# Splitting an excite, moving a block sum ahead of normalise, and re-ordering requests, head and end in an fp32 conv block kernel

## The chip, the cores and the metric

One core of a Trainium2 chip. The metric is the time of one execution on the device in microseconds (us), median of three runs.

## What is computed

`x` is (16, 768, 32, 32) in fp32. Layer 0 normalises x over 32 channel groups, applies three 768 by 768 products over the channels with a layer norm and an exact gelu behind the first two, and adds the result to x. Layer 1 normalises again, takes the mean over each image, gates the channels and adds:

```python
x = x + _L0_conv_ref(_gn(x), W1, b1, g1, beta1, W2, b2, g2, beta2, W3, b3)
# L0: h = gelu(ln(h @ W1.T + b1)); h = gelu(ln(h @ W2.T + b2)); h = h @ W3.T + b3
x = x + _L1_conv_ref(_gn(x), LW, Lb)
# L1: v * hardsigmoid(mean_hw(v) @ LW.T + Lb)
```

## The kernel before

Channels lie on 128 partitions, six per partition ("planes" `o` or `t`), an image has two tiles of 512 tokens. A block is three planes of one tile; four blocks make an image. The images go in eight pairs (a and b; `q` is the pair, `im` the image). Each pair has six jobs, by `role` r: 0 and 1 are W1 of a and b, 2 and 3 W2, 4 and 5 W3. Roles 0 to 3 are "fast": a Strassen-like form with 7 steps on blocks, sums of blocks (`t_sum`) as operands and sums of products (`add`) as results; roles 4 and 5 have 8 plain steps. A step is 27 matmuls of 128x512: each fp32 product is three in fp32r (hi by hi, lo by hi, hi by lo).

Every engine has a list written out by hand, job by job and step by step (k), and waits on semaphores; nothing re-orders it.

- PE (`step`): before step k it waits for the weight chunk, the operand (`op_ready`), and in `bank_free` for the PSUM bank: step 4 for add(n, 0), step 7 for add(n, 1), step 1 of the next job for add(n, 2), step 5 and 6 for `copy_out`. Between planes it runs the small sums: the layer norm variance row (L571), the group means of x (L577) and y (L583), and turns of W2 and W3 (L598).
- ScalarE: `high` (L727, the hi part of an operand), `copy_out` (L704, product plus bias into the target block), `square` (L717), `ln_var` (L735, the variance row), `gelu` (L743), `prep` (L751, group norm of x), `excite` (L758, gain and shift of a finished image, one plane of both tiles per instruction) and, on its own queue, the stores of the finished image (L762).
- VectorE: `low` (L998, lo part), `t_sum` (L1024), `add` (L1033, the "block sum"), `square_sum` (L1047), `normalise` (L1058), the residual `x1` (L1072), statistics (`y_stats` L1081, `x_stats` L1089 from planes in `xs`, `x_stats_here` L1098), `gn_mean_x` (L1108), `squeeze` (L1150, one row of LW times the means), `gate` (L1157 to L1166).
- GpSimd: the reciprocal roots (L966 to L974). SyncE (SP): loads, and for a layer norm the turn of the variance row (L436), the store of the roots (L441) and their spread to all partitions (L449).

A job's operands come through the previous layer's chain: the layer norm of job n - 1 (normalise, gelu of its four blocks) runs during job n on VectorE and ScalarE, and job n + 1 reads its blocks. In role 5 the statistics of the next pair's image b come from planes loaded to `xs` (L398), two buffers: plane t waits for x_stats(t - 2). `XS_LOAD` says in which step SP asks for them. `spread_means` (L453, L458) spreads an image's means for `squeeze`. At the end the last image's means go through a diagonal product on PE (L686) into PSUM, six products on VectorE (L1477) read them there, and SP stores twelve blocks (L553).

Of the kernel before, what the change touches and what calls it, by code (L numbers as in the profile page):

```python
# [14 lines left out]
T = C // P  # L15
# [130 lines left out]
W2_TURN = {(0, 7, 1): (0, 1), (1, 1, 0): (2, 3), (1, 3, 2): (4, 5), (1, 4, 1): (6, 7), (1, 5, 1): (8, 9),  # L146
# [6 lines left out]
STAGES = 4  # L153
N_W2 = 3 * FAST
# [3 lines left out]
XS_LOAD = {(4, 8): (0,), (5, 1): (1,), (5, 4): (2,), (5, 5): (3,), (5, 7): (4, 5)}  # L158


def program(nc, x, W1, b1, g1, beta1, W2, b2, g2, beta2, W3, b3, LW, Lb, out):
# [9 lines left out]
    with ctx:  # L171
# [145 lines left out]
        mean_made = sem("mean_made")  # L317
        rstd_ready = sem("rstd_ready")
# [52 lines left out]
        def _(sp):  # L371
# [184 lines left out]
            sp.wait_ge(end_stored, 16 * T * TILES)  # L556

        @code.tensor
        def _(pe):
# [107 lines left out]
            for tc in range(T):  # L667
                wait(pe, wsum_ready, tc - W_ROWS + 1)
                for o in range(T):
                    mm = nc.tensor.transpose(wt_row(tc)[:, o * P:(o + 1) * P], rows(W1_RAW)[:, o, tc:C:T], ident[:])  # L670
                mm.then_inc(wt_ready, 1)
            for m in range(2):
# [3 lines left out]
            gx_sum(0, 0)  # L676
            gx_sum(0, 1)
# [13 lines left out]
        def _(act):  # L691
# [129 lines left out]
            def job_fast(n):  # L821
                q, r = n // 6, role(n)
                late = n > 0 and fast(n - 1)
                for k in range(1, FAST + 1):
# [11 lines left out]
                    if k == 2:  # L836
# [28 lines left out]
                    if k == 6:  # L865
# [5 lines left out]
                        if r == 0 and q > 0:  # L871
                            prep(2 * q + 1, 3)
                    if k == 7:
# [10 lines left out]
                        if n == 0:  # L884
                            prep(1, 3)
                    weights(n, k)

            def job_plain(n):
                q, r = n // 6, role(n)
                nxt = q + 1 < PAIRS  # L890
                for k in range(1, PLAIN + 1):
# [23 lines left out]
                    if r == 5 and k == 6:  # L915
                        excite(2 * q, 0)
# [4 lines left out]
                    if r == 5 and k == 7:  # L921
                        excite(2 * q, 1)
# [3 lines left out]
            for tc in range(HALF + 1):  # L926
                take_row(tc)
            high_w1(0)
            for tc in range(HALF + 1, T):
                take_row(tc)  # L930
            high_w1(1)
            prep(0, 0)
            high(0, 0)
            high(0, 1)
# [59 lines left out]
        def _(dve):  # L994
# [254 lines left out]
            def job_first():  # L1249
# [3 lines left out]
                low(n, 2)  # L1253
                s_sum1(2, "S3", "W11", "W21", ALU.subtract)
# [27 lines left out]
            def job_fast(n):  # L1282
# [3 lines left out]
                for k in range(1, FAST + 1):  # L1286
# [59 lines left out]
            def job_plain(n):  # L1346
# [3 lines left out]
                for k in range(1, PLAIN + 1):  # L1350
# [38 lines left out]
                    if k == 6:  # L1389
# [3 lines left out]
                        else:  # L1393
                            squeeze(im, 4, 6)
# [3 lines left out]
                        if r == 5 and nxt:  # L1398
                            x_stats(q, 2)
# [19 lines left out]

            centre1(0)  # L1420
            x_stats_here(0, 0)
            centre1(1)
            centre1(2)
            x_stats_here(0, 1)
            centre1(3)
            low_w1(0)
            dve.wait_ge(vec_loaded, 8 * 16)
            for m in range(2):
                nc.vector.reduce_sum(wmean[:, 8 + m:9 + m], bias[m], AX.X).then_inc(bstep, 1)
            centre1(4)  # L1430
            x_stats_here(0, 2)
            centre1(5)
            for m in range(2):
# [5 lines left out]
            x_stats_here(0, 3)  # L1439
            gn_mean_x(0)  # L1440
            s_sum1(0, "S1", "W21", "W22", ALU.add)
            low_w1(1)
            gn_spread(0, 0)
            gn_var(0, 0)
            s_sum1(1, "S2", "S1", "W11", ALU.subtract)
            gn_shift(0)
            for i in range(1, 4):
                prep0(i)
            low(0, 0)
# [3 lines left out]
            t_sum(0, 3)  # L1453
# [18 lines left out]
            dve.wait_ge(mean_made, 1)  # L1472
            dve.wait_ge(end_loaded, 16)
            spread = products[:].rearrange("p a b -> p (a b)")[:, 0:C].rearrange("p (t j) -> p t j", t=T)
# [6 lines left out]
            for o in range(HALF):  # L1481
# [26 lines left out]
```

## Time and profile before

| | us |
|---|---|
| median of three runs | 2399.71 (2398.74 to 2402.67) |
| the profiled execution | 2401.93, its span 2400.2 |
| PE busy | 2292.6 (96%) |
| VectorE busy | 1856.8 (77%) |
| ScalarE busy | 1371.5 (57%) |
| DMA, mean of 16 engines | 232 GB/s |

Busy time of PE is an average over stages; what counts is where it waits, and for whom. Starts are microseconds from the start of the span. Line numbers are the kernel's.

### The profile page before, as it was taken

Reading aid. Unit: us, or ns where it says so; the run is one execution under the profiler, and the core shown is the slowest. Engines: PE = TensorE matmul, PEld = TensorE weight load, DVE = VectorE, ACT = ScalarE, POOL = GpSimd, SP = SyncE. Lnnn points to the kernel's source line nnn. Section 1 sums busy time; section 2 is a strip of 40 time slices with the busy share of each in tenths; the row PEclk is TensorE's granted clock in tenths of the full one; section 3 lists DMA queues with packets and bytes.
Section 4 is the critical chain, followed back from the end, with each engine's and each line's share of the span. In section 5 each row is a group of like instructions: output and inputs, shape, how many; then the busy total and the mean of one; then the engine's idle time right before and its main releaser. Section 6 shows DMA issues by size and latency. Waiting matters only on the chain.

```text
span 2400.2 us, 26315 instructions
## 1 busy us (share of the span) xinstructions
PE 2292.6 (96%) x9876; PEld 1823.3 (76%) x9876; DVE 1856.8 (77%) x2208; ACT 1371.5 (57%) x1480; POOL 107.1 (4%) x108
## 2 busy tenths in 40 slices
PE   5879999999999999999999999999999999999995
PEld 4668787777877777777887778777787777877784
DVE  7888678787787878786878768787678787787755
ACT  4667535764367724776356753577535774377721
POOL 0000000000000000000000000000000000000000
PEclk8989999999999999999999999999999999999998
DMA  6687757657577657765587465956757766577642
GB/s 233 217 296 247 261 182 294 232 205 278 173 264 252 245 196 260 249 247 200 195 302 257 176 217 196 343 195 217 266 186 286 242 224 250 205 268 262 221 147 105
DMA packets 175086, 557.55 MB, mean 232 GB/s; under 512 B 32496, under 2 KB 40944, under 8 KB 141680
## 3 DMA queue, kind: packets, MB, share of 16 engines
q1 hardware_dynamic: 149808, 508.65, 59.1%
q10 hardware_dynamic: 25152, 47.21, 5.5%
q8 instruction: 79, 1.29, 0.2%
q14 instruction: 47, 0.39, 0.1%
HBM read 483.94 MB, written 71.74 MB: 232 GB/s over the span
## 4 chain that ended last, share of the span: by engine, by line
PE 47%; issue 32%; DVE 9%; DMA 6%; ACT 3%; POOL 2%; SPq 0%; ACTq 0%; POOLq 0%; DVEq 0%
PE products L657 16%; PE products L659 15%; PE products L660 15%; DMA xs<-in_x 3%; DMA bc<-r_dram 2%; DVE grp L1058 2%; POOL scal L966 1%; PE small L571 1%; DMA r_dram<-scal 1%; DVE grp L1072 1%; DVE a_lo L998 1%; DVE ystat L1081 1%; DVE grp L1024 1%; ACT grp L704 1%; ACT a_hi L727 1%
## 5 line engine op out<-in xcount | busy, mean ns | idle before, releaser
L657 PE MATMUL products<-a_hi,wr 128*128 128x512 f32 x3168 | 1254.8, 396 | 40.2 <-DVE grp L1033 20.2
L659 PE MATMUL products<-a_hi,wr 128*128 128x512 f32 x3168 | 1238.4, 391 | 0.0
L660 PE MATMUL products<-a_lo,wr 128*128 128x512 f32 x3168 | 1237.0, 390 | 0.0
L657 PEld LDWEIGHTS products<-a_hi,wr 128*128 128x128 f32 x3168 | 597.9, 189 | 227.5 <-issue 95.8
L998 DVE TENSOR_TENSOR a_lo<-grp,a_hi 128x1536 fp32r<-128x1536 f32 x288 | 505.3, 1754 | 317.3 <-ACT a_hi L727 310.0
L727 ACT ACTIVATE a_hi<-grp 128x1536 fp32r<-128x1536 f32 x288 | 426.8, 1484 | 512.0 <-DVE grp L1024 278.0
L660 PEld LDWEIGHTS products<-a_lo,wr 128*128 128x128 f32 x3168 | 597.4, 189 | 126.4
L659 PEld LDWEIGHTS products<-a_hi,wr 128*128 128x128 f32 x3168 | 597.9, 189 | 118.5
L743 ACT ACTIVATE grp<-grp,vec 128x512 f32<-128x512 f32 x384 | 284.2, 804 | 191.7 <-DVE grp L1058 191.6
L1058 DVE TENSOR_TENSOR grp<-grp,bc 128x1536 f32<-128x1536 f32 x128 | 220.9, 1751 | 70.6 <-DMA bc<-r_dram 70.5
L704 ACT ACTIVATE grp<-products,vec 128x512 f32<-128x512 f32 x384 | 235.0, 679 | 2.3 <-PE products L660 2.0
L1024 DVE TENSOR_TENSOR grp<-grp 128x1536 f32<-128x1536 f32 x128 | 224.3, 1752 | 4.4 <-DVE sqsum L1047 3.2
L717 ACT ACTIVATE sq<-grp 128x1536 f32<-128x1536 f32 x128 | 189.2, 1478 | 44.2 <-DVE grp L1033 44.1
L1047 DVE TENSOR_TENSOR sqsum<-sqsum,sq 128x512 f32<-128x512 f32 x256 | 176.7, 690 | 9.9 <-ACT sq L717 3.3
L1033 DVE TENSOR_TENSOR grp<-products,grp 128x1536 f32<-128x1536 f32 x96 | 168.0, 1750 | 4.6 <-PE products L660 4.1
L966 POOL TENSOR_TENSOR scal<-scal 128x4 f32<-128x4 f32 x64 | 86.3, 1348 | 1424.2 <-DMA scal<-bc 1424.2
L1072 DVE SCALAR_TENSOR_TENSOR grp<-products,vec,grp 128x512 f32<-128x512 f32 x192 | 131.7, 741 | 21.4 <-PE products L660 21.2
L758 ACT ACTIVATE grp<-grp,scal 128x1024 f32<-128x1024 f32 x90 | 105.0, 1230 | 61.8 <-DVE scal L1166 59.5
L735 ACT ACTIVATE bc<-small,scal 1x512 f32<-1x512 f32 x64 | 43.1, 673 | 139.0 <-PE small L571 131.5
L1081 DVE BATCH_NORM_STATS2 ystat<-grp 128x6 f32<-128x512 f32 x192 | 119.7, 679 | 0.0
L751 ACT ACTIVATE grp<-grp,scal 128x1536 f32<-128x1536 f32 x61 | 99.1, 1672 | 12.5 <-DVE scal L1135 12.5
L1089 DVE BATCH_NORM_STATS2 xstat<-xs 128x6 f32<-128x512 f32 x84 | 53.8, 682 | 29.7 <-DMA xs<-in_x 29.7
(100 smaller groups left out, 564.3 us busy)
## 6 DMA issues: line engine op xcount, KB each, us to landing
wr<-w_dram SPq DMA_DIRECT2D x249, 1152.0 KB, 8.7
grp<-in_x SPq DMA_DIRECT2D x64, 768.0 KB, 12.9
grp<-in_x SPq DMA_DIRECT2D x32, 1536.0 KB, 13.4
out<-grp ACTq DMA_DIRECT2D x60, 768.0 KB, 7.4
xs<-in_x SPq DMA_DIRECT2D x42, 512.0 KB, 8.5
bc<-r_dram SPq DMA_DIRECT2D x64, 256.0 KB, 5.1
xs<-in_L_conv_W SPq DMA_DIRECT2D x35, 384.0 KB, 14.5
sq<-in_L_conv_W SPq DMA_DIRECT2D x32, 384.0 KB, 12.7
```

Source lines behind the costliest of these rows:

```text
L657: nc.tensor.matmul(acc, hi, a_hi[:, a, c, :], start=(fresh and c == 0), stop=False, skip_group_check=True)
L659: nc.tensor.matmul(acc, lo, a_hi[:, a, c, :], start=False, stop=False, skip_group_check=True)
L660: mm = nc.tensor.matmul(acc, hi, a_lo[:, a, c, :], start=False, stop=(c == HALF - 1), skip_group_check=True)
L704: nc.scalar.activation(dst[:, o, :], products[:, HALF * banks(n, k) + o, :], ACT.Identity, bias=bias[layer][:, c:c + 1], scale=1.0).then_i ...
L717: nc.scalar.activation(sq[:, no % 2], block(target(n), i), ACT.Square).then_inc(sq_ready, 1)
L727: nc.scalar.activation(a_hi[:, m % OPS], operand(n, j), ACT.Copy).then_inc(hi_ready, 1)
L743: g = nc.scalar.activation(t[:, o, :], t[:, o, :], ACT.Gelu, bias=bet[layer][:, c:c + 1], scale=gam[layer][:, c:c + 1])
L998: nc.vector.tensor_tensor(a_lo[:, m % OPS], operand(n, j), a_hi[:, m % OPS].bitcast(F32), ALU.subtract) \
L1024: nc.vector.tensor_tensor(*args, ALU.subtract).then_inc(t_made, 1)
L1033: nc.vector.tensor_tensor(t, products[:, HALF * g:HALF * (g + 1), :], t, ALU.add).then_inc(add_ready, 1)
L1047: op = nc.vector.tensor_tensor(total, a, b, ALU.add)
L1058: nc.vector.tensor_tensor(t, t, bc[:, tile, :].unsqueeze(1).to_broadcast([P, HALF, TOK]), ALU.mult) \
```

## The change

Six edits. (1) `excite` of image b takes a range of planes: in role 1 planes 0 and 1 in step 3, plane 2 and the store of half 0 in step 4 behind gelu 0, plane 3 in step 6, plane 4 in step 7; in role 2 plane 5 and the store of half 1 in step 2 behind the first variance row. (2) In roles 1 and 2 from job 7 on, VectorE runs add(n, 1) before normalise 1 and 2, and low(n+1, 0) stands before normalise 3. (3) x planes 2, 3 and 4 are asked for one step earlier, and x_stats(q, 2) stands ahead of squeeze and gate in role 5. (4) Turns 2 and 3 of W2 stand two planes later. (5) In the head the statistics of x come first, and the sums of W1 later. (6) At the end ScalarE copies the means out of PSUM into contiguous columns of `xs`, the products read them there, VectorE excites four planes and ScalarE two, and each stores its planes from its own queue (VectorE's by SP), one DMA per plane.

```diff
-W2_TURN = {(0, 7, 1): (0, 1), (1, 1, 0): (2, 3), ...
+W2_TURN = {(0, 7, 1): (0, 1), (1, 1, 2): (2, 3), ...
+END_DVE = 4
-XS_LOAD = {(4, 8): (0,), (5, 1): (1,), (5, 4): (2,), (5, 5): (3,), (5, 7): (4, 5)}
+XS_LOAD = {(4, 8): (0,), (5, 1): (1,), (5, 3): (2,), (5, 4): (3,), (5, 6): (4,), (5, 7): (5,)}
 # sync, end
-            for o in range(T):
-                if o < HALF:
-                    sp.wait_ge(out_ready, T * (B - 1) + o + 1)
-                else:
-                    sp.wait_ge(out2_ready, o - HALF + 1)
-                for tile in range(TILES):
-                    sp.dma_start(out_v[B - 1, :, o:o + 1, tile * TOK:(tile + 1) * TOK],
-                                 grp[:, place(PAIRS - 1, "Yb"), tile, o:o + 1, :]).then_inc(end_stored, 16)
+            for o in range(END_DVE):
+                sp.wait_ge(out_ready, T * (B - 1) + o + 1)
+                sp.dma_start(out_v[B - 1, :, o, :].rearrange("p (a n) -> p a n", a=TILES),
+                             grp[:, place(PAIRS - 1, "Yb"), :, o, :]).then_inc(end_stored, 16)
 # tensor, head: gx_sum(0, 0) and gx_sum(0, 1) ahead of the two bias sums
 # scalar
-            def excite(im, half):
+            def excite(im, first, end):
                 g = place(im // 2, "Yb" if im % 2 else "Ya")
                 act.wait_ge(gate_ready, im + 1)
-                for o in range(HALF * half, HALF * (half + 1)):
+                for o in range(first, end):
...
-                act.wait_ge(out_ready, T * im + HALF * (half + 1))
+                if end % HALF:
+                    return
+                half = end // HALF - 1
+                act.wait_ge(out_ready, T * im + end)
                 for tile in range(TILES):
...
                         if r == 2 and q > 0:            # k == 2, behind ln_var(n - 1, 0)
-                            excite(2 * q - 1, 1)
+                            excite(2 * q - 1, 5, 6)
                         if r == 1 and q > 0:            # k == 3, behind square(n, 0)
-                            excite(2 * q - 1, 0)
+                            excite(2 * q - 1, 0, 2)
+                        if r == 1 and q > 0:            # k == 4, behind gelu(n - 1, 0)
+                            excite(2 * q - 1, 2, 3)
+                        if r == 1 and q > 0:            # k == 6, behind gelu(n - 1, 2)
+                            excite(2 * q - 1, 3, 4)
+                        if r == 1 and q > 0:            # k == 7, behind square(n, 2)
+                            excite(2 * q - 1, 4, 5)
 # scalar, head: all six take_row, high_w1(0), prep(0, 0), high(0, 0), high_w1(1), high(0, 1)
 # scalar, end
+            act.wait_ge(mean_made, 1)
+            act.wait_ge(xstat_ready, 12 * B)
+            nc.scalar.activation(xs[:, 0:C].rearrange("p (j t) -> p t j", t=T),
+                                 products[:].rearrange("p a b -> p (a b)")[:, 0:C].rearrange("p (t j) -> p t j", t=T),
+                                 ACT.Copy).then_inc(mean_copied, 1)
             act.wait_ge(gate_ready, B)
-            for o in range(HALF, T):
+            for o in range(END_DVE, T):
...
+                act.wait_ge(out2_ready, o - END_DVE + 1)
+                act.dma_start(out_v[B - 1, :, o, :].rearrange("p (a n) -> p a n", a=TILES), t).then_inc(end_stored, 16)
 # vector, job_fast
                     if k == 5:
                         low(n, 6)
-                        if late:
+                        if late and (r == 3 or n <= W3_JOB):
                             normalise(n - 1, 1)
                             normalise(n - 1, 2)
                     if k == 6:
                         add(n, 1)
+                        if r in (1, 2) and n > W3_JOB:
+                            normalise(n - 1, 1)
+                            normalise(n - 1, 2)
+                        low(n + 1, 0)
                         if late:
                             normalise(n - 1, 3)
-                        low(n + 1, 0)
 # vector, job_plain, role 5, k == 6: x_stats(q, 2) from behind low(n + 1, 0) to ahead of squeeze(im, 4, 6)
 # vector, head: x_stats_here(0, i) ahead of centre1(i), gn_mean_x(0) ahead of centre1(3), low_w1(0) and (1),
 # s_sum1(0), s_sum1(1) and t_sum(0, 3) behind; the corrected biases behind prep0
 # vector, end
-            dve.wait_ge(mean_made, 1)
+            dve.wait_ge(mean_copied, 1)
...
-                row = lw_all[:, r, :].rearrange("p (j t) -> p t j", t=T)
-                nc.vector.scalar_tensor_tensor(out=row, in0=row, scalar=1.0, in1=spread, op0=ALU.mult, op1=ALU.mult,
+                row = lw_all[:, r, :]
+                nc.vector.scalar_tensor_tensor(out=row, in0=row, scalar=1.0, in1=xs[:, 0:C], op0=ALU.mult, op1=ALU.mult,
```

## Rows read from the trace of the kernel before

**Rows 1.** The page's groups: line, engine, operation; busy, mean ns, idle before.

```profile
L727 ACT ACTIVATE a_hi<-grp 128x1536 fp32r<-128x1536 f32 x288 | 426.8, 1484 | 512.0 <-DVE grp L1024 278.0
```

**Rows 2.** The waits of PE: us in total, times, longest.

```profile
PE products L657 <- DVE grp L1033: 20.2, 15, 3.0
...
PE turn L598 <- ACT grp L787: 9.9, 3, 6.5
...
PE products L657 <- DVE grp L1072: 3.7, 4, 2.0
```

**Rows 3.** Timeline of ScalarE, pair 6, roles 1 and 2: start, us, what.

```profile
1864.26 3.49 ACT L758 ACTIVATE grp<-grp,scal 128x1024 f32<-128x1024 f32 x3
...
1871.90 2.22 ACT L743 ACTIVATE grp<-grp,vec 128x512 f32<-128x512 f32 x3
...
1903.05 0.66 ACT L735 ACTIVATE bc<-small,scal 1x512 f32<-1x512 f32 x1
...
1907.14 0.92 ACTq L762 DMA_DIRECT2D out<-grp  x2
```

**Rows 4.** Timeline of VectorE, the same two jobs.

```profile
1868.27 1.76 DVE L1058 TENSOR_TENSOR grp<-grp,bc 128x1536 f32<-128x1536 f32 x1 [1.84 <-DMA bc<-r_dram]
...
1877.27 1.76 DVE L998 TENSOR_TENSOR a_lo<-grp,a_hi 128x1536 fp32r<-128x1536 f32 x1 [3.86 <-ACT a_hi L727]
1878.95 3.42 DVE L1058 TENSOR_TENSOR grp<-grp,bc 128x1536 f32<-128x1536 f32 x2
1882.28 1.75 DVE L1033 TENSOR_TENSOR grp<-products,grp 128x1536 f32<-128x1536 f32 x1
...
1887.29 1.75 DVE L1033 TENSOR_TENSOR grp<-products,grp 128x1536 f32<-128x1536 f32 x1
...
1916.95 1.76 DVE L1058 TENSOR_TENSOR grp<-grp,bc 128x1536 f32<-128x1536 f32 x1 [3.25 <-DMA bc<-r_dram]
...
1924.10 1.76 DVE L998 TENSOR_TENSOR a_lo<-grp,a_hi 128x1536 fp32r<-128x1536 f32 x1 [2.40 <-ACT a_hi L727]
```

**Rows 5.** Timeline of PE, first matmuls of a step behind a wait.

```profile
495.05 0.47 PE L657 MATMUL products<-a_hi,wr 128*128 128x512 f32 x1 [2.08 <-DVE grp L1033]
...
1884.18 0.47 PE L657 MATMUL products<-a_hi,wr 128*128 128x512 f32 x1 [0.61 <-DVE grp L1033]
```

**Rows 6.** DMA queues, 1910 to 1911 us: packets, MB, share of 16 engines.

```profile
q10 hardware_dynamic: 164, 0.33, 107.7%
```

**Rows 7.** Windows: stretch, busy us (count) per engine, PE clock, DMA share, GB/s.

```profile
480.00:500.00 20.00, 17.92 (x73) 14.35 (x72) 16.48 (x11) 14.05 (x18) 0.00 (x0) 0.91 0.73 286
...
2340.00:2360.00 20.00, 20.00 (x89) 16.54 (x89) 11.20 (x26) 5.82 (x6) 0.00 (x0) 1.00 0.19 70
```

**Rows 8.** Pair 2, role 5: timelines of SP, VectorE, PE; landing of `xs`.

```profile
901.15 0.43 SPq L453 DMA_DIRECT2D m_dram<-scal  x1
...
924.36 6.21 SPq L398 DMA_DIRECT2D xs<-in_x  x2
...
902.59 1.28 DVE L1089 BATCH_NORM_STATS2 xstat<-xs 128x6 f32<-128x512 f32 x2
...
908.84 0.96 DVE L1150 SCALAR_TENSOR_TENSOR sq<-sq,m_all 128x768 f32<-128x768 f32 x1 [0.64 <-DMA m_all<-m_dram]
...
934.26 1.29 DVE L1089 BATCH_NORM_STATS2 xstat<-xs 128x6 f32<-128x512 f32 x2 [4.06 <-DMA xs<-in_x]
...
941.25 0.35 PE L577 MATMUL small<-scal,gmean 128*128 128x1 f32 x2 [0.52 <-DVE scal L1108]
...
DMA to landing us min/median/max: 3.7/6.8/15.6
```

**Rows 9.** Groups by line and form: busy, mean ns, idle before.

```profile
L1150 DVE SCALAR_TENSOR_TENSOR xs<-xs,m_all 128x768 f32<-128x768 f32 x35 | 32.3, 954 | 1.5 <-DMA m_all<-m_dram 1.4
...
L1477 DVE SCALAR_TENSOR_TENSOR grp<-grp,products 128x768 f32<-128x768 f32 x6 | 8.5, 1490 | 3.0 <-PE products L686 3.0
...
L767 ACT ACTIVATE grp<-products 128x768 f32<-128x768 f32 x6 | 4.8, 806 | 5.4 <-PE products L670 5.4
```

More of the change, by code:

```diff
@@ L145 @@
 W2_PIECES = ["W11", "W12", "W22", "S1", "S3", "S2", "S4"]
-W2_TURN = {(0, 7, 1): (0, 1), (1, 1, 0): (2, 3), (1, 3, 2): (4, 5), (1, 4, 1): (6, 7), (1, 5, 1): (8, 9),
+W2_TURN = {(0, 7, 1): (0, 1), (1, 1, 2): (2, 3), (1, 3, 2): (4, 5), (1, 4, 1): (6, 7), (1, 5, 1): (8, 9),
            (1, 6, 2): (10, 11)}
@@ L317, in program @@
         mean_made = sem("mean_made")
+        mean_copied = sem("mean_copied")
         rstd_ready = sem("rstd_ready")
@@ L545, in _ @@
                             load_lw(2 * q - 1, 4, 6)
-            for o in range(T):
-                if o < HALF:
-                    sp.wait_ge(out_ready, T * (B - 1) + o + 1)
-                else:
-                    sp.wait_ge(out2_ready, o - HALF + 1)
-                for tile in range(TILES):
-                    sp.dma_start(out_v[B - 1, :, o:o + 1, tile * TOK:(tile + 1) * TOK],
-                                 grp[:, place(PAIRS - 1, "Yb"), tile, o:o + 1, :]).then_inc(end_stored, 16)
+            for o in range(END_DVE):
+                sp.wait_ge(out_ready, T * (B - 1) + o + 1)
+                sp.dma_start(out_v[B - 1, :, o, :].rearrange("p (a n) -> p a n", a=TILES),
+                             grp[:, place(PAIRS - 1, "Yb"), :, o, :]).then_inc(end_stored, 16)
             wait_stored(sp, B - 1)
-            sp.wait_ge(end_stored, 16 * T * TILES)
+            sp.wait_ge(end_stored, 16 * T)
         @code.tensor
@@ L671, in _ @@
                 mm.then_inc(wt_ready, 1)
+            gx_sum(0, 0)
+            gx_sum(0, 1)
             for m in range(2):
@@ L675, in _ @@
                 nc.tensor.matmul(small[:, 0:1], ones[:], wmean[:, 8 + m:9 + m], start=True, stop=True).then_inc(b_made, 1)
-            gx_sum(0, 0)
-            gx_sum(0, 1)
             for n in range(JOBS):
@@ L915, in job_plain @@
                     if r == 5 and k == 6:
-                        excite(2 * q, 0)
+                        excite(2 * q, 0, 3)
                     if k == 7 and (r == 4 or nxt):
@@ L921, in job_plain @@
                     if r == 5 and k == 7:
-                        excite(2 * q, 1)
+                        excite(2 * q, 3, 6)
             for n, v in enumerate((b1, b2, b3, g1, g2, beta1, beta2, Lb)):
                 act.dma_start(vec[:, n, :], v.rearrange("(p t) -> p t", p=P)).then_inc(vec_loaded, 16)
-            for tc in range(HALF + 1):
+            for tc in range(T):
                 take_row(tc)
             high_w1(0)
-            for tc in range(HALF + 1, T):
-                take_row(tc)
-            high_w1(1)
             prep(0, 0)
             high(0, 0)
+            high_w1(1)
             high(0, 1)
@@ L1253, in job_first @@
                 low(n, 2)
+                t_sum(n, 3)
                 s_sum1(2, "S3", "W11", "W21", ALU.subtract)
@@ L1393, in job_plain @@
                         else:
+                            if nxt:
+                                x_stats(q, 2)
                             squeeze(im, 4, 6)
@@ L1397, in job_plain @@
                             low(n + 1, 0)
-                        if r == 5 and nxt:
-                            x_stats(q, 2)
                     if k == 7:
@@ L1418, in job_plain @@
                                 gn_mean_x(im + 3)
+            x_stats_here(0, 0)
             centre1(0)
-            x_stats_here(0, 0)
+            x_stats_here(0, 1)
             centre1(1)
+            x_stats_here(0, 2)
             centre1(2)
-            x_stats_here(0, 1)
-            centre1(3)
-            low_w1(0)
             dve.wait_ge(vec_loaded, 8 * 16)
@@ L1429, in _ @@
                 nc.vector.reduce_sum(wmean[:, 8 + m:9 + m], bias[m], AX.X).then_inc(bstep, 1)
+            x_stats_here(0, 3)
+            gn_mean_x(0)
+            centre1(3)
             centre1(4)
-            x_stats_here(0, 2)
             centre1(5)
+            gn_spread(0, 0)
+            low_w1(0)
+            gn_var(0, 0)
+            gn_shift(0)
+            for i in range(1, 4):
+                prep0(i)
             for m in range(2):
@@ L1438, in _ @@
                 nc.vector.tensor_scalar(bias[m], bias[m], mean, None, ALU.add).then_inc(bstep, 1)
-            x_stats_here(0, 3)
-            gn_mean_x(0)
-            s_sum1(0, "S1", "W21", "W22", ALU.add)
+            low(0, 0)
             low_w1(1)
[L1443 to L1449, printed above, removed]
             t_sum(0, 1)
@@ L1452, in _ @@
             t_sum(0, 2)
-            t_sum(0, 3)
+            s_sum1(0, "S1", "W21", "W22", ALU.add)
+            s_sum1(1, "S2", "S1", "W11", ALU.subtract)
             job_first()
@@ L1471, in _ @@
                                     se[:, 0, :].unsqueeze(2).to_broadcast([P, T, P]), ALU.mult).then_inc(diag_ready, 1)
-            dve.wait_ge(mean_made, 1)
+            dve.wait_ge(mean_copied, 1)
             dve.wait_ge(end_loaded, 16)
-            spread = products[:].rearrange("p a b -> p (a b)")[:, 0:C].rearrange("p (t j) -> p t j", t=T)
             for r in range(T):
-                row = lw_all[:, r, :].rearrange("p (j t) -> p t j", t=T)
-                nc.vector.scalar_tensor_tensor(out=row, in0=row, scalar=1.0, in1=spread, op0=ALU.mult, op1=ALU.mult,
+                row = lw_all[:, r, :]
+                nc.vector.scalar_tensor_tensor(out=row, in0=row, scalar=1.0, in1=xs[:, 0:C], op0=ALU.mult, op1=ALU.mult,
                                                accum_out=se[:, 1, r:r + 1]).then_inc(z_ready, 1)
@@ L1480, in _ @@
             dve.wait_ge(gate_ready, B)
-            for o in range(HALF):
+            for o in range(END_DVE):
                 t = grp[:, place(PAIRS - 1, "Yb"), :, o, :]
```

## The prediction

> **What bounds the kernel now.** First the page: TensorE is busy 96% of the span, so a gain must come out of its idle time, and a loss is whatever makes it wait longer. Next the waits of PE: the steps wait for VectorE's block sum at L1033 15 times, 20.2 us in all, longest 3.0; for the residual sum at L1072 3.7 us; for the taken halves of W2 at L787 9.9 us, all in pair 0 [rows 2]. The step's length is read from a stretch without a wait: 89 matmuls in 20 us, so 27 take 6.1 us [rows 7]. Then the timelines of one ordinary pair, the seventh (q = 6), for ScalarE and VectorE [rows 3, 4], with the place where PE waits [rows 5]. There the reader is to see a chain over three engines that runs level with PE: normalise of block 0 (L1058), its gelu (L743), copy_out(n, 2), high(n, 6), low(n, 6), then the block sum. The last `low` of a job in role 1 ends at 1877.27 + 1.76 = 1879.03; I call this S. Two normalises stand between S and the block sum (1882.28 to 1884.03), and PE starts step 7 at 1884.18 [rows 4, 5]. PE is thus paced by the list order on VectorE and ScalarE, in roles 1 and 2 of every pair but the first.
>
> **The block sum ahead of normalise.** One large VectorE instruction follows the other after 1.67 us (two from 1878.95 to 1882.28) [rows 4]. Before, step 7 starts at S + 5.15, and the next job 6.2 later, at S + 11.4; the sum add(n, 2), which that job's first step also needs, is over at 1887.29 + 1.75, S + 10.0, and holds nobody [rows 4].
> After, add(n, 1) comes first and is over at S + 1.7: step 7 no longer waits. But normalise of block 1 is now over at S + 3.4 instead of S + 1.7, and ScalarE, which works its list in order, stands at the gelu of block 1 until then. Queued behind this gelu are high(n+1, 0), square, two more gelus, high(n+1, 1). The gelu takes 2.22 [rows 3], high 1.48 [rows 1]; with 0.1 overlap high(n+1, 0) is over at S + 7.05. VectorE has done normalise 2 by S + 5.0 and now waits 2 us at low(n+1, 0), as the new list puts it ahead of normalise 3. So low ends at S + 8.8, normalise 3 at S + 10.45, add(n, 2) at S + 12.15, and the first step of the next job, which waits for that sum (`bank_free`), starts at S + 12.3. The wait is not removed: it goes from step 7 to step 1 of the next job, and for the same S it is 0.9 later.
>
> **The excite of b by planes, role 1.** Three planes took 3.49 ahead of high(n, 5), and the store's issue about 0.9, as in role 2 (0.92) [rows 3]. Now two planes stand there; the third and the store's issue stand behind the gelu of block 0, ahead of copy_out(n, 2). So 2.2 us leave the chain at one place and return at another. S would stay, if the gelu at 1871.90 could move up by all of it; its normalise is over only at 1868.27 + 1.76 = 1870.03 [rows 3, 4], so it moves 1.85, and S is 0.35 late. Where normalise comes later, S is later still, at most by the whole 2.2. I take 0.35. Next job at +0.35 + 0.9 = 1.25.
>
> **Role 2.** Two things reach into it. All that ScalarE has behind the late gelu is late by the 1.67 of one sum, and a fourth plane of b (3.49/3 = 1.16) stands ahead of high(n+1, 1): low(n+1, 1), the sums t_sum and, over them, the variance row of the job come 2.8 later than S. Against this, the stores of b go out sooner behind the first variance row: now 0.66 + 1.16 after it starts, before 1907.14 − 1903.05 = 4.1 [rows 3]; the second row of variance, which stood behind three planes, is no longer behind them, and this is hidden, since it is the first tile's spread that the chain waits for (3.25 at 1916.95) [rows 4]. How much sooner does that spread land? While b's stores run, queue q10 takes 107.7% of the engines, and nothing of SP's queue moves [rows 6]. With the stores 2.2 earlier the spread finds the queue free 2.2 earlier at best; but the small store of the reciprocal roots, which went out just ahead of them, now falls into them, and nothing is won at worst. I take 1.0. So low(n, 6), before at 1924.10 + 1.76 = 1925.86 [rows 4], ends 0.35 + 2.8 − 1.0 = 2.15 later, at 1928.0, and the third job starts 2.15 + 0.9 = 3.1 later than before.
> The Trainium skill (DMA: Bandwidth & Descriptors, Queues, rings and completion order) says that each DMA engine takes turns between the queues it has work for. Rows 6 don't show turns; by that rule the gain would be the 2.2, role 2 only 1.9 late, and it is a rival below.
>
> **The clock.** Before, the third job begins 1925.86 − 1879.03 = 46.8 us after the second, with a wait of some 1.35 (20.2 over 15 [rows 2]) in it, so about 45.4 unhindered. Now it is 1928.0 + 12.3 against 1879.4 + 12.3, 48.6: PE waits some 3.2 at the third job's first step. An idle time of 2.08 [rows 5] was followed by a stretch at 0.91 of the full clock over 20 us [rows 7]: 1.8 us of clock lost, that is 3.6 us at the lower level, 1.2 GHz. So I add 1.7 per pair. Pair 1 already has such a drop in role 2 [rows 5, 7], and pair 4 alike; it counts in the other five: 5 × (3.1 + 1.7) + 2 × 3.1 = 30.2 us.
>
> **The x planes (role 5 and into role 0).** Plane 3 is now asked for in step 4, ahead of `spread_means` on SP. Its request waits for x_stats(1), over at 902.59 + 1.28 = 903.87, and the store of the means, before at 901.15, stands behind it: 3.2 later with the issue [rows 8]. VectorE, which waited 0.64 for the spread of the means at 908.84, waits 3.2 more; squeeze, gate, the excite of a on ScalarE and high and low of the next job follow. x_stats(2) ahead of squeeze lets plane 4 come in time, and the wait of 4.06 at 934.26 goes [rows 8]: the residual sum comes when it did. But plane 5 waits for x_stats(3), and this now stands 4 us later, so its request goes from 924.36 + 6.21 = 930.6 to 934.4. With the median of 6.8 to landing [rows 8] it is there at 941.2; x_stats(5) and the mean behind it take two us more, so the sum over groups, for which PE waits 0.52 until 941.25 [rows 8], comes at 943.2, 2.0 later. Seven times 2.0 is 14; the waits for L1072, 3.7 [rows 2], come back: +10.3. Bounds: if the store of the means is not held, or plane 5 lands 2 us faster, −3.7; if b's next image and weight chunks, queued on SP behind plane 5, come late too, +20.
>
> **The head and pair 0.** The head puts statistics of x first, so the first product comes some 3 us sooner. Yet S1, S2, the third difference and the other sums still have to pass through VectorE ahead of the mean of image 1, for which PE waits in job 0; nothing is taken off VectorE, and a wait for POOL's root is less covered. Value 0, between −1 and +2. The turns of W2 two planes later reach one of the three waits behind L787, and not the longest: at best 9.9 − 6.5 = 3.4 [rows 2] goes. The next turns wait on the same ScalarE list, so I take 0.
>
> **The end.** Six products with the means take 1.49 each from PSUM with strided rows; from contiguous SBUF the same form takes 0.954 [rows 9]. Six times the difference is 3.2; ScalarE's copy of 768 columns out of PSUM costs 0.81 [rows 9] and a handover 0.1, so −2.3 (−1.5 if strided writes double the copy). The stores carry the same bytes on the same engines; three planes against four on VectorE hide behind them: 0.
>
> **Sum.** 30.2 + 10.3 − 2.3 = +38.2 us on the profiled execution's 2401.93, so 2440.1. This execution is 2.2 above the median of the runs, 2399.71; the forecast for the median is 2438.
>
> **Rivals.**
> *Faster.* With the planes out of the way high(n, 6) might come so early that S lies before the start of step 6. Then S + 12.3 is within two steps, and neither step 7 nor the next job waits. That would give back 20.2 + 3.7 + 2.3 = 26 us: 2373. For it: the third plane and a store really leave the place ahead of high(n, 5). Against it: they return behind the gelu, and PE idled 0.61 before step 7 [rows 5], which began at S + 5.15: without that it was due at S + 4.5, so step 6 began 6.1 before, at S − 1.6. It decides from S 1.6 earlier than now. 0.13.
> *Queues take turns.* Role 2 gains 2.2 at its spread, the wait at the third job is near 2 and the clock stays: 7 × 1.9 + 10.3 − 2.3 = +21: 2421. For it: the stores do leave 2.2 sooner. Against it: rows 6. It is the case in which the skill's rule above holds. 0.15.
> *Heavier.* The queue behind plane 5 costs another 1 to 1.5 per pair and role 3 inherits lateness: 7 × 1.7 = +12 and more, 2450 to 2475. 0.12.
> *It does nothing.* The wait only changes its place, because S comes 0.9 earlier: 2396 to 2403. 0.05.
> *The forecast.* 0.55, own range 2424 to 2455.
>
> **How the numbers follow.** A difference of 0.2%, 4.8 us, is about what a measurement of this kernel can tell. Slower are the forecast, the turns and the heavier case, 0.82; same 0.05; faster 0.13. The range goes from 2396, which leaves out the faster case, to 2460, which cuts the heavier one in half.
>
> **What would show it.** In the changed profile the wait at L657 for L1033 should stay, but with its place at the first step of roles 2 and 3 and more us in total, 40 or more; VectorE should wait about 2 us at low(n+1, 0) for high; ScalarE 1.7 us longer at the gelu of block 1; L1150 in role 5 some 3 us for the means; the 4.06 at L1089 should move from plane 4 to plane 5; L1477 near 0.95 us. I am wrong if step 1 of roles 2 and 3 starts without a wait, which S tells, or if plane 5 is there when x_stats(5) asks.

## The result, and the profile after

The changed kernel takes 2464.4 us (median of four runs, 2458.1 to 2472.7) against 2399.2 for the kernel before: a ratio of 1.027, 95% interval 1.024 to 1.031. The forecast was slower, 2438, with a range to 2460. The sign holds; the median lies 4.4 us above the range, and the loss is 65 us instead of 38. All times of rows and windows below are from one profiled execution of each kernel, 2458.1 us for the changed one and 2401.9 for the one before.

The waits of PE first. The columns are us in total, times, longest; line 1046 is the block sum, 1121 the mean of x (11.2 us in the kernel before).

```profile
PE products L655 <- DVE grp L1046: 49.8, 16, 3.9
PE small L575 <- DVE scal L1121: 26.7, 9, 6.0
```

The wait for the block sum was not removed, it grew from 20.2 [rows 2] to 49.8. Where it stands is seen in the timelines of pair 6. VectorE, role 1, then role 2:

```profile
1917.88 1.76 DVE L1011 TENSOR_TENSOR a_lo<-grp,a_hi 128x1536 fp32r<-128x1536 f32 x1 [4.88 <-ACT a_hi L725]
1919.55 1.75 DVE L1046 TENSOR_TENSOR grp<-products,grp 128x1536 f32<-128x1536 f32 x1
1921.22 3.42 DVE L1071 TENSOR_TENSOR grp<-grp,bc 128x1536 f32<-128x1536 f32 x2
...
1926.65 1.76 DVE L1011 TENSOR_TENSOR a_lo<-grp,a_hi 128x1536 fp32r<-128x1536 f32 x1 [2.01 <-ACT a_hi L725]
...
1929.99 1.75 DVE L1046 TENSOR_TENSOR grp<-products,grp 128x1536 f32<-128x1536 f32 x1
...
1962.77 1.76 DVE L1071 TENSOR_TENSOR grp<-grp,bc 128x1536 f32<-128x1536 f32 x1 [7.11 <-DMA bc<-r_dram]
...
1969.92 1.76 DVE L1011 TENSOR_TENSOR a_lo<-grp,a_hi 128x1536 fp32r<-128x1536 f32 x1 [2.40 <-ACT a_hi L725]
```

S is 1919.64 (1917.88 + 1.76). The list now reads low, block sum, two normalises, 2.01 of waiting at low(n+1, 0), normalise 3, add(n, 2) until 1931.74. Step 7 of role 1 waits for nothing in any of pairs 1 to 7; PE waits at the first steps of the next jobs instead. PE, first matmuls of roles 2 and 3, in pairs 3 and 6:

```profile
1048.15 0.77 PE L655 MATMUL products<-a_hi,wr 128*128 128x512 f32 x1 [3.05 <-DVE grp L1046]
...
1099.57 0.77 PE L655 MATMUL products<-a_hi,wr 128*128 128x512 f32 x1 [3.75 <-DVE grp L1046]
...
1931.89 0.76 PE L655 MATMUL products<-a_hi,wr 128*128 128x512 f32 x1 [2.56 <-DVE grp L1046]
...
1983.93 0.47 PE L655 MATMUL products<-a_hi,wr 128*128 128x512 f32 x1 [2.60 <-DVE grp L1046]
```

1931.89 is S + 12.25. Windows over the first 20 us of roles 2 and 3 of pair 3 show the price in clock (stretch, busy us per engine, then PE's granted clock and the DMA columns):

```profile
1048.00:1058.00 10.00, 9.85 (x37) 8.07 (x38) 8.61 (x10) 9.52 (x11) 0.00 (x0) 0.84 0.20 79
1058.00:1068.00 10.00, 10.00 (x40) 6.34 (x39) 8.69 (x7) 7.18 (x9) 1.01 (x1) 1.00 0.29 84
1099.00:1109.00 10.00, 9.43 (x36) 7.74 (x37) 9.54 (x10) 8.27 (x11) 0.00 (x0) 0.83 0.18 68
1109.00:1119.00 10.00, 10.00 (x40) 6.35 (x39) 8.10 (x7) 5.15 (x7) 1.01 (x1) 1.00 0.33 117
```

Behind both waits the clock is 0.84 and 0.83 over 10 us, that is 3.2 and 3.4 us at 1.2 GHz, and 1.00 in the 10 us that follow.

Now what the range missed. In role 2 VectorE waits 7.11 for the spread of the reciprocal roots (before 3.25 [rows 4]). SyncE's issues of the small store of the roots and of the spread, which waits for it to land, are these two lines in the kernel after:

```profile
1950.22 0.32 SPq L443 DMA_DIRECT2D r_dram<-scal  x1
...
1957.64 0.32 SPq L451 DMA_DIRECT2D bc<-r_dram  x1
```

ScalarE's issue of b's stores, in the same job:

```profile
1948.28 0.92 ACTq L764 DMA_DIRECT2D out<-grp  x2
```

SyncE in the kernel before, same pair and role:

```profile
1906.77 0.32 SPq L441 DMA_DIRECT2D r_dram<-scal  x1
...
1910.87 0.32 SPq L449 DMA_DIRECT2D bc<-r_dram  x1
```

4.1 us became 7.4. What runs meanwhile, by queue, from 1955 to 1957 us (packets, MB, share of 16 engines):

```profile
q10 hardware_dynamic: 292, 0.57, 103.3%
q1 hardware_dynamic: 201, 0.00, 7.5%
```

q10 carries b's stores, issued on ScalarE's queue at 1948.28, 1.9 us ahead of the small store. Before, they were issued at 1907.14, 0.4 behind it. A load of weights stands ahead of the small store on SyncE's own queue in both kernels; it lands 6.4 us after its issue instead of 6.0, so 0.4 of the 3.3 us is its part.

The kernel before had one such case of its own. In its pair 4 b's stores went out 1.1 us ahead of the small store, and the spread was issued 6.5 after it; in the other six pairs they went out 0.3 to 0.4 behind it, and it took 3.4 to 4.1. That job took 51.2 us, against 46.7 to 49.2 in the others. ScalarE and SyncE, pair 4 of the kernel before:

```profile
1331.10 0.92 ACTq L762 DMA_DIRECT2D out<-grp  x2
...
1332.16 0.32 SPq L441 DMA_DIRECT2D r_dram<-scal  x1
...
1338.64 0.32 SPq L449 DMA_DIRECT2D bc<-r_dram  x1
```

The price was thus in the trace that the prediction was read from, but not in pair 6.

Role 1 is late for another reason. ScalarE between the gelu of block 0 and copy_out(n, 2), pair 6:

```profile
1910.03 2.23 ACT L741 ACTIVATE grp<-grp,vec 128x512 f32<-128x512 f32 x3 [0.50 <-DVE grp L1071]
1912.16 1.23 ACT L757 ACTIVATE grp<-grp,scal 128x1024 f32<-128x1024 f32 x1
1913.42 1.15 ACTq L764 DMA_DIRECT2D out<-grp  x2
1914.62 1.84 ACT L702 ACTIVATE grp<-products,vec 128x512 f32<-128x512 f32 x3 [1.23 <-issue]
```

The plane and the two issues take 2.4 us here (1914.62 − 1912.26). The gelu starts 26.05 after the job (1883.98), before 27.58 (1871.90 − 1844.32): 1.5 sooner, so S, 35.66 after the start instead of 34.71, is 0.95 late.

Role 5 of pair 2, SyncE (store of the means, request of plane 5) and VectorE (first squeeze, last plane of x):

```profile
921.25 0.43 SPq L455 DMA_DIRECT2D m_dram<-scal  x1
...
950.56 0.33 SPq L400 DMA_DIRECT2D xs<-in_x  x1
```

```profile
928.27 0.96 DVE L1163 SCALAR_TENSOR_TENSOR sq<-sq,m_all 128x768 f32<-128x768 f32 x1 [3.08 <-DMA m_all<-m_dram]
...
957.74 1.29 DVE L1102 BATCH_NORM_STATS2 xstat<-xs 128x6 f32<-128x512 f32 x2 [2.26 <-DMA xs<-in_x]
```

The squeeze waits 3.08 instead of 0.64, plane 4 comes in time, and the wait is now at plane 5, whose request is out 47.8 after the job's first matmul (903.07) instead of 44.5 (930.57 − 886.09). PE in role 0 waits 2.52 for the mean, before 0.52 [rows 8]:

```profile
959.79 0.35 PE L575 MATMUL small<-scal,gmean 128*128 128x1 f32 x2 [2.52 <-DVE scal L1121]
```

The end: the products take 956 ns, the copy 1.51 us (groups by form: count, busy, mean ns; then ScalarE's timeline).

```profile
L1492 DVE SCALAR_TENSOR_TENSOR grp<-grp,xs 128x768 f32<-128x768 f32 x6 | 5.4, 956 | 4.6 <-ACT xs L948 4.6
```

```profile
2437.14 1.51 ACT L948 ACTIVATE xs<-products 128x768 f32<-128x768 f32 x1 [19.07 <-PE products L684]
```

### The profile page after: what moved, and what is told of

It reads as the page before. It is cut to its first block, busy times and chain, and to the rows that moved or that the text cites. A ratio compares the mean times of both kernels' runs of the same rounds, so it can differ in the third digit from the quotient of the medians.

```text
span 2456.3 us, 26311 instructions
## 1 busy us (share of the span) xinstructions
PE 2313.8 (94%) x9876; PEld 1839.6 (75%) x9876; DVE 1854.1 (75%) x2209; ACT 1374.0 (56%) x1480; POOL 108.3 (4%) x108
## 4 chain that ended last, share of the span: by engine, by line
issue 36%; PE 35%; DVE 14%; DMA 8%; ACT 4%; POOL 2%; ACTq 0%; SPq 0%; DVEq 0%; POOLq 0%
PE products L655 11%; PE products L657 11%; PE products L658 11%; DMA r_dram<-scal 2%; DMA xs<-in_x 2%; DVE grp L1037 2%; DVE xstat L1102 2%; DVE grp L1071 2%; DMA bc<-r_dram 2%; ACT a_hi L725 1%; DVE a_lo L1011 1%; POOL scal L979 1%; DVE grp L1046 1%; PE small L569 1%; DVE grp L1085 1%
## 5 line engine op out<-in xcount | busy, mean ns | idle before, releaser
L655 PE MATMUL products<-a_hi,wr 128*128 128x512 f32 x3168 | 1264.3, 399 | 63.7 <-DVE grp L1046 49.8
L1111 DVE BATCH_NORM_STATS2 xstat<-grp 128x6 f32<-128x512 f32 x108 | 66.3, 676 | 12.1 <-DMA grp<-in_x 12.1
## 6 DMA issues: line engine op xcount, KB each, us to landing
grp<-in_x SPq DMA_DIRECT2D x32, 1536.0 KB, 13.2
```

What stands on the lines that cost most here:

```text
L655: nc.tensor.matmul(acc, hi, a_hi[:, a, c, :], start=(fresh and c == 0), stop=False, skip_group_check=True)
```

## The experiments

All times are compared with the kernel before by ratio, as it took 2399 to 2406 us in the several series of runs. For each profile, the mean length of a job (pairs 1 to 7, from first matmul to first matmul) and S after the job's start are worked out from the timelines of PE and VectorE; "S1 to S2" is from S of role 1 to S of role 2 and so on; "spread" is from the issue of the small store of the roots to the issue of the spread in role 2. This table is used below:

```
                 ratio    role 1  role 2  role 3   S1 to S2  S2 to S3   spread
before           1        46.80   47.94   45.19    47.6      44.9       4.1
changed          1.027    48.71   51.68   46.65    51.7      46.7       7.3
e10 (changed)    1.028    49.27   51.97   46.61    52.0      46.7       7.5
e1_order_back    1.019    48.33   51.15   45.20    50.3      45.5       7.7
e2_excite_back   1.014    47.43   49.00   46.80    49.0      47.0       4.0
e3_x_back        1.021    49.43   52.10   47.12    52.1      47.2       7.6
e4_small_store   1.014    48.61   48.85   47.14    48.7      47.7       3.9
e9_store_early   1.016    48.81   49.21   45.77    49.2      46.6       3.6
e5_order_alone   1.011    47.47   49.27   46.68    49.3      46.7       4.0
e6_order_mixed   0.998    46.48   46.08   46.64    47.1      45.0       3.9
e7_best          0.997    45.85   46.33   46.59    47.3      44.9       3.9
e8_best2         0.985    45.47   45.35   45.19    45.5      42.7       4.6
```

**The changed kernel again** (e10_changed_again), beside e8 and e9.

> The changed kernel itself once more, so that it stands beside the runs of the same chip: 1.025 to 1.029 of the kernel before.

2470.2 us, 1.028 (1.025 to 1.031). Its row of the table shows how far two executions of one kernel differ: 0.6 us in role 1, 0.3 in role 2.

**Edit 2 undone** (e1_order_back).

```diff
-                        if late and (r == 3 or n <= W3_JOB):
+                        if late:
                             normalise(n - 1, 1)
...
-                        if r in (1, 2) and n > W3_JOB:
-                            normalise(n - 1, 1)
-                            normalise(n - 1, 2)
-                        low(n + 1, 0)
                         if late:
                             normalise(n - 1, 3)
+                        low(n + 1, 0)
```

> Edit 2 undone: in roles 1 and 2 the two normalises stand again ahead of the block sum, and low(n+1, 0) behind normalise 3. Theory (the chain over three engines sets the time): the next job starts at S + 11.5 instead of S + 12.25, the gelu of block 1 is 1.67 earlier and with it the variance row of the next job, so the third job starts some 2.5 earlier; but PE then waits over 2 us at step 7 of role 2 instead of at the first step, so the clock falls there instead. 12 to 20 us less than the changed kernel: some 2440 to 2452. Rival (the order is the whole loss): all 50 us of roles 1 to 3 come back, 2410 or less.

2450.6 us, 1.019 (1.017 to 1.020): about 20 us come back, not 50. S1 to S2 is 1.4 shorter (the one sum by which the gelu was late takes 1.7); role 3 is back at 45.20, since the long wait now falls into step 7 of role 2 (2.93 in pair 6). The small store is still late (spread 7.7). The order is part of the loss, not the whole.

**Edit 1 undone** (e2_excite_back).

```diff
-                            excite(2 * q - 1, 5, 6)
+                            excite(2 * q - 1, 3, 6)
-                            excite(2 * q - 1, 0, 2)
+                            excite(2 * q - 1, 0, 3)
-                            excite(2 * q - 1, 2, 3)
-                            excite(2 * q - 1, 3, 4)
-                            excite(2 * q - 1, 4, 5)
```

> Edit 1 undone: image b's excite in two halves of three planes again, the other edits kept. Theory (the planes and the store cost more than predicted): S in role 1 goes from 36.5 after the job's start back to 35.3; the store of the roots in role 2 lands after 3.7 us again instead of 7.3, and the spread for the first normalise comes 15.6 after the variance row instead of 16.8; no plane stands ahead of high(n+1, 1), 1.2 more. 3.7 per pair, 26 us: 2430 to 2442. Rival (the order alone did it): no more than 5 us back, 2459 or more.

2439.3 us, 1.014 (1.012 to 1.016): some 33 us come back, more than the 26 expected. S of role 1 falls from 36.5 to 35.1, the spread is issued 4.0 after the store again. The excite by planes is the larger half of the loss.

**Edit 3 undone** (e3_x_back): XS_LOAD and the place of x_stats(q, 2) as before.

```diff
-XS_LOAD = {(4, 8): (0,), (5, 1): (1,), (5, 3): (2,), (5, 4): (3,), (5, 6): (4,), (5, 7): (5,)}
+XS_LOAD = {(4, 8): (0,), (5, 1): (1,), (5, 4): (2,), (5, 5): (3,), (5, 7): (4, 5)}
```

> Edit 3 undone: x planes asked for in their old steps, x_stats(q, 2) behind low again. Theory: role 0 falls from 46.6 to 45.2 or 45.3, role 5 rises from 49.95 to about 50.4, 10 us less in all: 2448 to 2458. Rival (the planes are hidden, and the 2 us in role 0 come from roles 1 to 3 of the pair before): role 0 stays at 46.6 and the time where it is, 2458 to 2473.

2457.8 us, 1.021 (1.019 to 1.023). In its profile role 0 falls from 47.2 on the mean to 45.0 and role 5 rises from 49.95 to 50.5, 11.7 us in all over seven pairs. The 2 us of role 0 belong to the planes. Roles 1 to 3, which the edit leaves alone, took 1.6 longer per pair in this execution than in the profiled one of the changed kernel, so that the gain doesn't show in the two spans.

**The store of half 1 made small** (e4_small_store), to take the suspected transfer away and leave every list as it is; the rest of that half is left out of the output.

```diff
+                    if im % 2 and half:
+                        act.dma_start(out_v[im, :, HALF:HALF + 1, tile * TOK:tile * TOK + P],
+                                      block(g, 2 * tile + half)[:, 0:1, 0:P]).then_inc(stored[half], 16)
+                        continue
```

> The changed kernel, but the store of half 1 of each image b, in role 2, writes only 128 tokens of one plane per tile (64 KB instead of 768); the rest of that half is left out of the output. The lists of all engines stay. Theory (the stores, issued 2 us sooner, now stand ahead of the small store of the reciprocal roots): that store lands after 4 us or less instead of 7.3, the first normalise of role 2 comes 3 to 4 us sooner, role 2 falls from 51.7 to 48 to 49, and the stall ahead of role 3, with its fall of the clock, gets smaller: 20 to 35 us less, 2430 to 2445. Rival (role 2 is late by the lists of ScalarE and VectorE alone): role 2 stays within 0.5 of 51.7, and the time within 5 us.

2441.8 us, 1.014 (1.012 to 1.016), some 31 us less than the changed kernel. SyncE in role 2 of pair 6, the store of the roots and the spread:

```profile
1948.35 0.32 SPq L443 DMA_DIRECT2D r_dram<-scal  x1
...
1952.11 0.32 SPq L451 DMA_DIRECT2D bc<-r_dram  x1
```

3.8 us again, and role 2 falls by 2.8 with its lists untouched: the store's bytes were in the way. Role 3 gains nothing of it (47.14), as it now starts sooner against the chain and waits at its own step 7 in every pair (0.18 to 2.11); that was not foreseen. Between the two profiled executions the gain is 9.6 us, not 31: role 2 gives back 19.8 over seven pairs, and roles 0, 3 and 5 and pair 0 take half of it again.

**The same store 11 us sooner** (e9_store_early), with the whole output written.

```diff
-                            excite(2 * q - 1, 5, 6)
...
-                            excite(2 * q - 1, 4, 5)
+                            excite(2 * q - 1, 4, 6)
```

> The changed kernel with plane 5 of b and the store of half 1 in role 1, behind plane 4, so that these stores go out some 10 us ahead of the small store of the reciprocal roots; the output is whole. ScalarE's list is 2 us longer there. Theory (the stores stand in the way of the small store): the small store lands after 3.5 to 4.5 us instead of 7.3 and the first normalise of role 2 ends 13 to 14 us after the variance row starts instead of 17.7; the row itself is 1.5 to 2 later; role 2 ends 1.5 to 2.5 sooner, 10 to 17 us in all: 0.993 to 0.996 of the changed kernel. Rival (only the lists count): the 2 us of the longer list are lost in every pair and the time grows by 10 to 15 us.

2441.3 us, 1.016 (1.014 to 1.018), 0.988 of the changed kernel and so better than expected. In pair 6 the stores go out at 1929.32, and then:

```profile
1942.12 0.32 SPq L443 DMA_DIRECT2D r_dram<-scal  x1
...
1946.09 0.32 SPq L451 DMA_DIRECT2D bc<-r_dram  x1
```

4.0 us. The variance row is 1.0 later for the longer list, the first normalise ends 14.2 after it instead of 17.7, and S1 to S2 is 2.5 shorter. Two different ways of clearing the path give the same answer: from the start of the variance row to S role 2 takes 21.9 in e4 and 21.4 here, against 24.9 in the changed kernel.

**Edit 2 alone on the kernel before** (e5_order_alone).

> The kernel before with edit 2 alone. Theory: the wait at step 7 of roles 1 and 2 goes and stands at the first step of the next job, S + 12.25 instead of S + 11.5; role 2's variance row is 1.7 later by the late gelu; two stalls over 2 us per pair, of which the one ahead of role 3 costs 1.5 of clock. 3 to 4 per pair: 2420 to 2428. Rival (a wait that goes is a gain): the 20 us of waits at L1033 come back, 2380 to 2385.

2427.4 us, 1.011 (1.009 to 1.012): the new order by itself costs 25 us. S1 to S2 and S2 to S3 are both longer by 1.7 and 1.8, which is one large VectorE instruction, and the waits at L1033 rise to 31.6 us.

**Another order on the kernel before** (e6_order_mixed): ScalarE gets its gelu first, then comes the block sum.

```diff
+                mixed = r in (1, 2) and n > W3_JOB
                         if late:
                             normalise(n - 1, 1)
+                        if late and not mixed:
                             normalise(n - 1, 2)
                     if k == 6:
                         add(n, 1)
+                        if mixed:
+                            normalise(n - 1, 2)
+                            add(n, 2)
+                            low(n + 1, 0)
                         if late:
                             normalise(n - 1, 3)
```

> The kernel before with another order in roles 1 and 2: normalise 1, add(n, 1), normalise 2, add(n, 2), low(n+1, 0), normalise 3. Theory (what counts is that ScalarE gets its gelu of block 1 as early as before while the block sum comes before PE is due): step 7 does not wait, the next job starts without the block sum, S + 10 instead of S + 11.5. Role 1 falls to 45.2 or 45.3. Role 2 then starts 1.5 earlier against its lists, so S of role 2 is 37.6 after its start and the wait comes back as 2 us or so at its end; the half rate of the clock in two pairs goes. 2 per pair and 3 more: 2380 to 2388. Rival (the chain is paced by the lists alone): the time stays, 2395 to 2402.

2397.4 us, 0.998 (0.997 to 0.999): the theory missed here and its rival, that the lists alone pace these jobs, held. PE starts roles 2 and 3 without waiting at the first step, but S1 to S2 is only 0.5 shorter and S2 to S3 the same. In role 3, whose order is the old one, the wait is back (PE, step 7 of pair 6):

```profile
1970.12 0.47 PE L657 MATMUL products<-a_hi,wr 128*128 128x512 f32 x1 [1.24 <-DVE grp L1033]
```

What PE saves at a step it pays at the next one at which it meets the chain.

**The mixed order with head, end and mended x planes** (e7_best): edits 4 to 6 as changed, plane 3 asked for behind the spread of the means.

```diff
+XS_LOAD = {(4, 8): (0,), (5, 1): (1,), (5, 3): (2,), (5, 5): (3,), (5, 6): (4,), (5, 7): (5,)}
```

> The order of the run before this one, with edits 4 to 6 (turns of W2, head, end) as changed, the excite of b in halves as before, and the x planes so that plane 3 is asked for one step later than in the change (behind the spread of the means) while x_stats(q, 2) stands ahead of squeeze. Theory: on top of the order, 3 us for the head and pair 0, 1 for the end, 3 to 4 for role 5, and role 0 does not lose: 2370 to 2382. Rival (plane 5 is late in any case, as its statistics wait for plane 3): role 0 pays 2 us per pair, 2385 to 2395.

2394.7 us, 0.997 (0.996 to 0.998), not the 2370 to 2382 expected. Role 5 keeps its 49.9 and role 0 costs 45.7, half a us too much, since x_stats(5) still waits for plane 5. Roles 1 to 3 take 138.8 per pair, 139.2 in the run before: the rest of the miss is that run's.

**The chain itself shortened** (e8_best2), on top of the last version.

```diff
+                mixed = late and n > W3_JOB
...
                         copy_out(n, 0)
+                        if late and n > W3_JOB:
+                            ln_var(n - 1, 0)
                         high(n, 3)
...
                     if k == 7:
+                        if r == 5 and nxt:
+                            x_stats(q, 3)
                         if r == 4 or nxt:
                             low(n + 1, 1)
```

> The last version with three more edits: the mixed order in role 3 too; on ScalarE the first variance row ahead of high(n, 3) in the fast jobs; x_stats(q, 3) ahead of low(n+1, 1), so that plane 5 is asked for sooner. Theory (the chain over lists and transfers, from one S to the next, is the clock of roles 1 to 3, and the row stands 1.5 to 2.4 behind high in it): S of roles 2 and 3 comes 2 sooner, roles 1 to 3 fall from 138.8 per pair to 136 or 137, and role 0 to 45.0: 2365 to 2376 on a chip where the kernel before takes 2402. Rival (PE's own place for the row, in step 2, sets it, or the transfers behind the row): S stays, and role 3 alone gains 1.3 per pair, 2380 to 2388.

2368.0 us, 0.985 (0.983 to 0.987): faster than both kernels. ScalarE takes the variance row 11.35 to 11.41 after the job's start instead of 12.3 to 13.3 in the kernel before, S1 to S2 is 45.5, and roles 1 to 3 take 136.0 per pair, where the shortest jobs of each role add up to 135.6. Role 0 did not fall as expected: it takes 45.7, not 45.0. PE's waits for the block sum:

```profile
PE products L655 <- DVE grp L1042: 3.4, 1, 3.4
```

One is left of the 15 of the kernel before. Windows over roles 1, 2 and 3 of pair 6 have PE busy throughout at full clock:

```profile
1816.00:1862.00 46.00, 46.00 (x199) 36.06 (x198) 38.78 (x40) 32.38 (x37) 4.59 (x2) 1.00 0.73 248
1862.00:1907.00 45.00, 45.00 (x194) 35.34 (x193) 36.86 (x28) 35.26 (x40) 2.38 (x2) 1.00 0.65 230
1907.00:1952.00 45.00, 45.00 (x194) 35.34 (x193) 37.85 (x30) 32.88 (x39) 3.31 (x2) 1.00 0.62 214
```

Its three edits ran together; which of them gave how much was not taken apart, beyond what the places of the waits tell.

## Why the prediction was wrong

Terms of the sum, and the same from the two profiled executions (seven pairs, us):

| term | predicted | measured |
|---|---|---|
| roles 1 to 3 | +30.2 | +49.9 |
| x planes, roles 5 and 0 | +10.3 | −3.7 + 13.9 = +10.2 |
| head and pair 0 | 0 | −4.6 + 2.0 = −2.6 |
| end | −2.3 | 30.0 − 31.35 = −1.3 |
| profiled execution | +38.2 | +56.2 |

The failed step is in "Role 2": the stores of b go out sooner, the small store "now falls into them, and nothing is won at worst. I take 1.0". The worst was no zero gain but a loss. From the start of the variance row to S took 23.5 before and takes 24.9 now: 1.4 lost where 1.0 was booked as gained. That is 2.4 per pair, 17 of the 20 us that roles 1 to 3 lost beyond the forecast. The argument looked at how long the spread waits for q10 and took the small store ahead of it, with its own landing, for something that can only lose what the spread wins. But the two are in series: the spread's issue waits for the store's landing, and 7.3 − 4.1 = 3.2 late at the store is more than the 1.8 that the spread itself saves (from its issue to the normalise 6.5 before, 4.7 now). e4 and e9 show the cause: with the stores' bytes or their place changed the small store is 3.9 and 3.6 from the spread again, and role 2 is 2.8 and 2.5 shorter. e2 shows the sum, and pair 4 of the kernel before could have shown the price.

The second term off is S in role 1, predicted 0.35 late. It is 1.17 on the mean (35.29 to 36.46), 0.8 more. The plane and the store's issue cost 2.4 to 2.5 instead of 2.2, and the gelu moves by 1.3 on the mean (28.16 to 26.86), not 1.85, since normalise 0 is over at 26.8 in the new profile. The price was read off pair 6, where the gelu started 1.87 after its normalise; in pairs 1, 2 and 4 of the kernel before it followed at once, so it could move no further than its normalise did. One pair stood for seven. The two terms make 3.2 per pair where 2.8 was missed; the largest piece on the other side is the end of role 2, where the new order cost 0.4 (S + 11.84 before, 12.25 now) and not 0.9.

What held: the chain of the new order (S + 12.25 on the mean, predicted 12.3; the old one S + 11.5 in role 1, predicted 11.4), with 2.01 of waiting at low(n+1, 0); the variance row of the next job 2.7 later than S, predicted 2.8; the x planes to 0.1 us, with the store of the means held and the wait moved from plane 4 to plane 5. The clock came out near its size for another reason than was written. It falls at the start of role 2 in all seven pairs and of role 3 in five: the first step of role 2 takes 7.95 on the mean and that of role 3 7.49, without a wait 6.12. In role 2 this costs nothing: the lists have the variance row at 14.57 in each of the seven pairs, and PE has it at 11.35 + 1.8 = 13.2, as the last version's 11.35 with a full clock tells. The pairs of e4 agree: the first step of role 2 takes 7.84 in three of them and 8.75 to 9.06 in four, and the row stands at 14.56 to 14.58 in all. Role 3 is 1.46 longer than before on the mean, 1.4 to 2.9 in the five pairs with the fall and 0.4 in the two without. This part is read from pairs that differ, not tried by itself.

At the end the copy took 1.51, about the doubled price that the lower bound allowed for strided writes; its output is strided, but that this is the reason was not tried. The head brought the first matmul forward by 4.6, of which pair 0 gave 2.0 back; the gain of 2.6 lies outside the bounds of −1 and +2 that were given for it.

The last part is the step from the profiled execution to the median. Of the 26.5 us between forecast (2437.9) and median the terms above make 18.0, and this step 8.5: the median was taken as 2.2 below the profiled execution, and here the profiled one was the fastest of four, 6.3 below the median. By itself, at 2458.1, it lies within the range; that the median doesn't is owed to this spread as much as to role 2. The executions of the changed kernel spread over 14.6 us, those of the kernel before over 5.2; the slowest of the changed ones shows a granted clock of 0.969 on the mean, the fastest 0.977. Why the clock differs between executions was not tried.

Of the rivals none is the case that came. "Heavier" had the place of the time, 2450 to 2475, but put it on the queue behind plane 5 and on role 3, and x planes and role 3 came out near the forecast. "Queues take turns" gave 2421. The Trainium skill (DMA: Bandwidth & Descriptors, Queues, rings and completion order) says that each DMA engine takes turns, by the packet, between the queues that have work; the window above agrees, with 201 packets of SyncE's queue beside 292 of ScalarE's in 2 us, where [rows 6] has one queue alone. But turns don't save the small store, which came 3.2 us late all the same.

## What to carry to other kernels

Where a small transfer is one link of a chain of handovers, price each link: a bulk store moved a few us sooner to help the last link can land on an earlier one, and the loss adds up. Jobs that run level with a chain over several engines are paced from one of its marks to the next (here S to S), so a wait taken away at one step comes back at the next, until the chain itself is shortened; find the instruction in it that stands behind another for no reason, as the variance row stood behind high. A price read in one repetition should be read in all of them before it is multiplied.

## What the runs showed of the hardware

A wait of 2.56 at role 2 of pair 6 was followed by a matmul of 0.76 and a first step of 7.77 at a clock of 0.78; one of 2.60 at role 3, 52 us later, by a matmul of 0.47 and a first step of 6.22 at 1.00. So the length of one wait alone does not tell whether the clock falls. In e9 a wait of 2.32 at the first step of role 3 was followed by a step of 6.21, in the changed kernel one of 2.33 by a step of 7.82.

From the issue of the small store to that of the spread it took 2.4 to 4.9 us in the pairs of e2, e4 and e9 and in six pairs of the kernel before, where no bulk store had been issued on the other queue in the 3 us ahead of it or (e4) only a small one, and 6.4 to 7.8 with 1.5 MB issued there 1.1 to 3.3 us ahead (the changed kernel, and pair 4 of the kernel before).
